# Attention in a vision tower: the bank waits of the next two units placed ahead of the mask product

## What was changed

In the unit functions of TensorE's program, the waits for the banks of the transposed unit that follows and of the score unit after it are issued between a score unit's products and its mask product. `claim` remembers what has been waited for, so each wait is still issued once. The order of all products stays.

```diff
--- before.py
+++ after.py
@@ -1469,10 +1469,13 @@
                 fT = (fT_hi, fT_lo)
                 cT = (cT_hi, cT_lo)
 
+                claimed = set()
+
                 def claim(*unit):
 
-                    if before[unit] > 0:
+                    if before[unit] > 0 and unit not in claimed:
                         pe.wait_ge(drained[bank_of[unit]], before[unit])
+                    claimed.add(unit)
                     return bank[bank_of[unit]]
 
                 def product(dst, pairs, lows=0, lows_ready=()):
@@ -1505,7 +1508,7 @@
                                                        rows[:, i, f * P:f * P + P], ident)
                     last.then_inc(filled[bank_of[(stage, k, p)]], 1)
 
-                def scores(k, hd, u):
+                def scores(k, hd, u, claimed_ahead):
 
                     slot = hd % (2 * GH)
                     if u == 0 and hd % 2 == 0:
@@ -1519,6 +1522,8 @@
                         nc.tensor.matmul(dst[:, c:c + n], q_stack[0:ROWS, slot, i * P:i * P + P],
                                          k_stack[0:ROWS, slot, 0:n], start=i == tiles[0], stop=False,
                                          skip_group_check=True)
+                    for unit in claimed_ahead:
+                        claim(*unit)
                     c = S_AT[tiles[0]][1] + P * tiles[0]
                     last = nc.tensor.matmul(dst[:, c:c + P * len(tiles)], ident_b[:, :],
                                             causal_b[:, :].unsqueeze(1).broadcast_to([P, len(tiles), P]),
@@ -1576,15 +1581,23 @@
                 def attend(k, image, slot):
                     for step in steps_of(k):
                         head, last_head = head_at(step - LAG), head_at(step - LAG - 1)
+
+                        def ahead(u):
+
+                            units = [("sT", *head, u)] if head else []
+                            if head_at(step + (u == 2)):
+                                units.append(("s", *head_at(step + (u == 2)), (u + 1) % 3))
+                            return units
+
                         if head_at(step):
-                            scores(*head_at(step), 0)
+                            scores(*head_at(step), 0, ahead(0))
                         if head:
                             transposed_scores(*head, 0)
                         slot()
                         if pair_at(step):
                             shift_rows(*pair_at(step))
                         if head_at(step):
-                            scores(*head_at(step), 1)
+                            scores(*head_at(step), 1, ahead(1))
                         if head:
                             transposed_scores(*head, 1)
                         if last_head and last_head[1] % GH == GH - 1:
@@ -1595,7 +1608,7 @@
                             sum_values(part, parts[part]["attend"], hd // GH)
                         slot()
                         if head_at(step):
-                            scores(*head_at(step), 2)
+                            scores(*head_at(step), 2, ahead(2))
                         if head:
                             transposed_scores(*head, 2)
                         slot()
```

## The computation

```python
h = einsum('bhid,oi,od->bho', x, weighted_sum, weight)       # tokens: 512 per image, 256 features
h = concatenate([cls_tok, h], axis=1)
n = layernorm(h)
c_kv = n @ W_kv_down
k, v, q = heads(c_kv @ W_k_up), heads(c_kv @ W_v_up), heads(n @ W_q)      # 16 heads of 16
scores = einsum('bqhd,bkhd->bhqk', q, k) + einsum('bqr,bkr->bqk', q_rope, k_rope)[:, None]
scores = where(causal, -inf, scores / scale)
h = h + einsum('bhqk,bkhd->bqhd', softmax(scores), v).reshape(...) @ W_o
h = h + ternary_ffn(layernorm(h))
```

## Where the time went without the edit

| | us |
|---|---|
| median of 3 runs (lowest, highest) | 293.65 (290.75, 295.64) |
| the profiled execution, its own time | 291.43 |
| its span on the slowest core | 289.3 |
| spans of the eight cores | 280.9 to 289.3 |
| TensorE busy in that span | 259.9 (90%) |
| VectorE, ScalarE, GpSimd busy | 180.8, 115.8, 87.9 |

### Profiler output for the unedited kernel

One profiled execution on the slowest core, in us unless ns is written; L12 is line 12 of the kernel. 1 busy time (PEld: TensorE's weight loads), 2 busy tenths in 40 slices (PEclk: granted clock), 3 DMA queues, 4 the chain that ended last, 5 costly groups with the idle time before them and its releaser, 6 DMA issues.

```text
span 289.3 us, 4804 instructions; the slowest of 8 cores (280.9 to 289.3 us)
## 1 busy us (share of the span) xinstructions
PE 259.9 (90%) x1754; PEld 201.7 (70%) x1754; DVE 180.8 (62%) x447; ACT 115.8 (40%) x217; POOL 87.9 (30%) x132
## 2 busy tenths in 40 slices
PE   6597799986999995999999999999996987979794
PEld 6596667974677584488647676785753686979793
DVE  0958926168498583236527588675830299997872
ACT  1644214131254463123316455444655543415530
POOL 1663500020025812011615142132224071444441
PEclk9799689959599999575559999999998699999868
DMA  7980207999410569703043422022000000000031
GB/s 173 291 286 1 73 2 256 212 198 281 145 47 10 170 222 189 241 2 88 3 91 87 97 56 57 3 54 57 0 0 0 2 0 3 0 0 2 2 109 36
DMA packets 14252, 25.64 MB, mean 89 GB/s; under 512 B 2067, under 2 KB 5526, under 8 KB 14230
## 3 DMA queue, kind: packets, MB, share of 16 engines
q1 hardware_dynamic: 13942, 24.57, 31.9%
q10 hardware_dynamic: 288, 0.78, 1.0%
HBM read 14.85 MB, written 7.34 MB: 77 GB/s over the span
## 4 chain that ended last, share of the span: by engine, by line
PE 63%; DVE 16%; issue 6%; DMA 5%; ACT 4%; POOL 4%; SPq 1%; POOLq 0%; DVEq 0%; ACTq 0%
PE bank L1484 12%; PE bank L1552 10%; PE bank L1519 9%; PE bank L1570 8%; PE bank L1556 8%; PE bank L1533 6%; PE bank L1523 3%; PE bank L1790 3%; DMA oT<-in_L_tok_weighted_sum 2%; DVE qk L1089 2%; DVE qk L1357 2%; DMA x_in<-in_x 2%; DVE xn_next L1099 2%; PE bank L1504 2%; POOL prod L884 1%
## 5 line engine op out<-in xcount | busy, mean ns | idle before, releaser
L1281 DVE TENSOR_REDUCE row_max<-bank 128x1 f32<-128x384 f32 (+3 forms) x128 | 57.7, 484 | 33.2 <-PE bank L1523 32.1
L912 ACT ACTIVATE probs_room<-bank 128x512 f32<-128x512 f32 (+1 forms) x96 | 48.5, 525 | 48.9 <-PE bank L1556 48.4
L765 POOL TENSOR_SCALAR_AFFINE_SELECT probs_room<-probs_room 128x256 f32<-128x256 f32 x64 | 25.1, 416 | 93.8 <-ACT probs_room L912 93.8
L1552 PE MATMUL bank<-q_stack,k_stack 80*128 80x512 f32 (+3 forms) x128 | 51.4, 413 | 1.2 <-ACT probs_room L912 1.2
L1519 PE MATMUL bank<-k_stack,q_stack 80*128 80x384 f32 (+3 forms) x128 | 40.9, 367 | 4.6 <-issue 3.1
L1519 PEld LDWEIGHTS bank<-k_stack,q_stack 80*128 80x128 f32 x128 | 24.5, 210 | 11.3 <-issue 8.3
L1552 PEld LDWEIGHTS bank<-q_stack,k_stack 80*128 80x128 f32 x128 | 27.7, 216 | 3.6 <-issue 1.6
L1570 PE MATMUL bank<-probs_room,v 128*32 128x512 f32 (+3 forms) x256 | 24.9, 542 | 1.5 <-POOL probs_room L765 1.5
L1523 PE MATMUL bank<-causal_b,ident_b 128*128 128x128 bf16 (+1 forms) x96 | 25.7, 268 | 0.0
L1556 PE MATMUL bank<-q_cross,k_cross 66*128 66x512 f32 (+1 forms) x64 | 23.6, 369 | 0.0
L1745 PE MATMUL bank<-down_T,qk 128*128 128x256 f32 x128 | 18.9, 293 | 4.6 <-DVE qk L1089 4.6
(11 more groups left out here) (199 smaller groups left out, 500.9 us busy)
## 6 DMA issues: line engine op xcount, KB each, us to landing
qk_scratch<-qk SPq DMA_DIRECT2D x8, 512.0 KB, 5.0
x_in<-in_x SPq DMA_DIRECT2D x12, 256.0 KB, 7.2
q_stack<-qk_scratch SPq DMA_DIRECT2D x16, 192.0 KB, 3.6
k_stack<-qk_scratch SPq DMA_DIRECT2D x16, 192.0 KB, 4.1
qk_scratch<-qk SPq DMA_DIRECT2D x8, 256.0 KB, 5.4
probs_room<-in_x SPq DMA_DIRECT2D x4, 256.0 KB, 8.8
q_stack<-rope SPq DMA_DIRECT2D x8, 128.0 KB, 2.7
k_stack<-rope SPq DMA_DIRECT2D x8, 128.0 KB, 2.5
```

What stands on the lines that cost most here:

```text
L765: ins = nc.gpsimd.affine_select(pair, pair, [[0, 2], [1, P]], ALU.is_ge, 0.0, base=0, channel_multiplier=-1)
L912: nc.scalar.activation(probs_T[:, at % P_RING, 512 * u:512 * u + n], of("sT", *head, u)[:, 0:n], ACT.Exp, scale=SCALE).then_inc(drained[ba ...
L1281: last = nc.vector.reduce_max(row_max[:, hd % 2, i:i + 1], of("s", k, hd, u)[:, c:c + P * (i + 1)], AX_X)
L1552: nc.tensor.matmul(dst[:, c:c + n], k_stack[0:ROWS, slot, keys], q_stack[0:ROWS, slot, j * P:T], start=j == tiles[0], stop=False, skip_gro ...
```

## Forecast, written ahead of the run

The prediction took TensorE to bound the kernel in the attention; a gain of 0.7 us and a cost of another 0.7 us summed to nil, giving 293.6 us, range 290.3 to 296.8, with 0.92 for within 2%.

## Measured

The kernel now needs 8.1% more time.

The kernel with the change takes 315.68 us (median of 4 runs, 312.36 to 324.22) against 293.13 us (290.75 to 295.64): the ratio is 1.0812, with a 95% interval of 1.0726 to 1.0899. It is slower by 8%, outside the 290.3 to 296.8 us of the prediction. The profiled execution took 316.23 us, its span 313.9 us.

What follows compares the result with a forecast made beforehand.

Steps and rivals of the forecast that it cites:

- That TensorE bounds the attention, and that no work is added: Middle of the span: TensorE busy 36.00 us of 36.00 and 49.87 of 50.00; the change adds or removes no product.
- The gain: At 96 masks, weight loads held back by met waits: some 0.03 us each, at most 2.9 us, 0.7 us expected.
- The cost of asking for the next score unit's bank too soon: At the masks, TensorE waits for undrained banks: a third of the 32 heads, 0.07 us each, another 0.7 us.
- The way to the other side: VectorE work ahead of row maxima in most heads: about 0.25 us in each of 32, 8 us, 301.6 us; chance 0.05.

## Looking back

### Why the prediction was wrong

**The main cause.** Three banks are handed out in turn to the score units and to the shift unit, which TensorE runs in every second head (the odd ones) between score units 0 and 1. In the odd heads the change makes TensorE wait, at the mask of score unit 0, for the bank that score unit 1 will use. That bank holds unit 2 of the head before, filled just one score unit earlier, and VectorE has mostly not finished reading it. On the eight cores the masks wait 12.2 to 13.5 us for row maxima, where such waits came to 0.6 to 1.6 us before. Moved alone, this wait makes the kernel about 5% slower (308.6 us against 293.65 us, ratio 1.0541); with it alone left in its old place the change costs 1.7% (298.5 us) instead of 8.1%. TensorE issues its products in order, so a wait that is not met holds the mask and also the transposed unit, the filler and the shift unit behind it, none of which need that bank. At its old place these covered the whole delay of VectorE.

Of the program order: the Trainium skill, "TensorE: Matmul & The Clock Gate", section "Step-by-step: what each phase is for", says that the products stay in program order and only weight loads are pulled ahead. The trace after the change agrees: in one such head (mask at 191.91 us on core 4) no product ran for the 1.1 us in which TensorE waited, though the transposed unit's bank was free.

**That TensorE bounds the attention, and that no work is added: right.** TensorE was busy for 36.00 us of 36.00 in one stretch of the attention before, and new waits there did lengthen the span. The 1754 products and VectorE's busy time of 180.8 us are the same after.

**The gain: weight loads held up less by waits that are already met, 0.7 us in all; not seen.** With the transposed units' waits moved alone the kernel took 293.6 us, ratio 0.9986 (0.9941 to 1.0031). A gain of 0.7 us lies within that interval and cannot be told from none.

**The cost of asking for the next score unit's bank too soon, "a third of the 32 heads, 0.07 us each, another 0.7 us": this is the step that failed.** It took one mask of unit 0, at 93.81 us in the trace before, found that the bank was drained 0.26 us ahead of it, and spread that margin over all heads. The reading itself was good: the trace has the row maximum ending 0.25 us ahead of that mask. But that mask belongs to an even head, where the next unit's bank was last filled two units earlier. The step carried this over to every head, as if score unit 1 always followed upon score unit 1 of the head before in its bank. But the shift unit takes a place in the same ring of three banks in every second head, so in odd heads the bank is that of unit 2 of the head before, one unit earlier. There the trace before has the row maximum ending after the mask's start in 13 or 14 of 15 heads, by up to 2.9 us and by 11.3 to 12.8 us in all. The cost was too small by a factor of over 15, and it could be read from the trace of the kernel before: the end of the draining instruction less the start of the place to which its wait moves. The odd heads are not the whole miss. The other early score waits were late by 4.6 to 5.6 us in the same trace, and with them and without the wait in the odd heads the kernel took 298.5 us, still above the 296.8 us that the prediction allowed.

**The way to the other side**, a kernel of 301.6 us, was named with the right engine: VectorE's filler work standing ahead of a row maximum (a piece of 0.69 us in one such head). It was given 0.25 us in each of 32 heads and a chance of 0.05. The lateness came in 13 or 14 heads, with 0.8 us each on average over the 15 odd ones, and what singles these heads out is the bank order.

**Why 22.5 us, when the waits for row maxima sum to 12.2 to 13.5 us on a core.** Part of the rest goes with TensorE's clock, which the traces show at 1.2 or 2.4 GHz. So the time of a core at half clock can be worked out as 2 x (1 - granted clock) x span. Over eleven executions of the kernel before and three of the changed one the mean core rose from 286.1 to 303.3 us in span, and from 58.7 to 77.2 us at half clock. Within either kernel the cores lie near a line, their spans rising by 0.33 us (before) and 0.42 us (after) per us at half clock; at 60 us of it the lines stand at 286.5 and 296.2 us. So by these lines about 9.7 us of the mean core's 17.2 us come at an equal clock, and about 7.5 us go with the lower one; the slowest core, which makes the time, has a further 5 us. In the trace of core 7 after the change a stretch at the low clock follows such a wait: the stretch with the 1.36 us wait at the mask of 84.38 us, and the stretch that begins with it (span, busy PE, PEld, DVE, ACT, POOL, clock, DMA share, GB/s):

```profile
77.60:84.40 6.80, 5.30 (x30) 3.82 (x29) 4.16 (x10) 2.66 (x5) 0.77 (x2) 1.00 0.23 94
84.40:94.60 10.20, 10.20 (x33) 6.82 (x33) 4.56 (x11) 2.85 (x6) 0.76 (x2) 0.50 0.18 39
```

Before, the same core has a granted clock of 1.00, the 2.4 GHz level, for 37.6 us on end in this part of the attention:

```profile
80.20:117.80 37.60, 33.59 (x218) 23.55 (x217) 25.45 (x58) 18.46 (x36) 13.61 (x20) 1.00 0.49 118
```

In the first stretch TensorE was busy for 5.30 of 6.80 us; in the second it runs without a gap at a granted clock of 0.50, which is the 1.2 GHz level. The kernel before has half-clock stretches too, so not each one comes from a moved wait. That the waits bring the added ones is the pattern of the traces and of the cores' spans; no run kept the waits and the clock apart, so the 7.5 us are an account and not a proof. The Trainium skill, "TensorE: Matmul & The Clock Gate", section "Terms", gives as the price of a throttled time roughly that time x (1 - K/N), K/N being the share of the clock that is granted; at half clock this is 0.5 us per us. The lines through the cores here give 0.33 and 0.42, somewhat less.

### What to carry to other kernels

Before a wait is moved ahead of anything, list from the trace, for every instance of the loop, when the instruction that it waits for ended and when the instruction at the new place starts; the sum of the positive differences is the first estimate of the cost (here, on one core, 11.4 us read in advance and 10.2 us of waits measured with that wait moved alone; the kernel's time rose by 15.0 us). Take the last user of each buffer from the order of allocation and not from the names of the units: a second kind of unit in the same ring makes the distance differ from one iteration to the next. On an engine that issues in order, as TensorE does its products here, a wait that sits late costs nothing while independent work ahead of it covers the delay; a wait that moves ahead of this work should have a measured gain to set against that.

### What the runs showed of the hardware that was not expected

- Waits ahead of the mask's weight load that were met already did not show in the time: with the transposed units' waits moved there alone, 293.6 us against 293.65 us. Each mask starts 0.02 us later after the product ahead of it, and the product behind it follows 0.02 us sooner.
- Short stalls can cost more than their own time. Waits of 12.2 to 13.5 us on a core stand beside 17.2 us on the mean core and 22.5 us in the kernel's time, with 18.5 us more at half clock. It is not so in every kernel: with the one wait directly behind the transposed unit, the moved wait took 5.5 to 6.3 us on the eight cores, the mean core's span rose by 4.9 us, and its time at half clock by 1 to 2 us only. What makes the difference stays open.
